# Attention sums kept transposed and normalised by channel rows, in a kernel of two feed-forwards around an attention

## The chip, the cores and the metric

One core of a Trainium2 chip runs the whole program. The metric is the device time of one execution in microseconds; the kernel before took 2486.67 us (median of 3 runs, 2484.15 to 2492.75).

## The reference, cut to what matters

Three blocks run one after the other on x of 8 batches, 1024 positions and 256 channels: a feed-forward block (attention over positions with 4 heads, then a mixture of experts), a causal attention with 16 heads, and a second feed-forward block. The change is in the middle one:

```python
x = x + 0.5 * ffn(layernorm(x))
x = x + attn(layernorm(x))          # the change is here
x = x + 0.5 * ffn(layernorm(x))

# attn: H = 16 heads of D = 16
q, k, v = split(x @ W_attn.T + b_attn)
att = softmax(where(causal, q k^T / sqrt(D) + rel_bias, -inf))
y = att @ v                          # 8, 16, 1024, 16 -> 8, 1024, 256
return y @ W_proj.T + b_proj
```

## The kernel before, in words

The middle block has three stages. `attention_qkv` writes q and k as bf16 parts to DRAM and keeps v in `vall` (128 positions by 32 units by 8 blocks by 64 columns). `attention_core` works through 32 units (`NU`): one unit is a batch and four heads, 1024 positions. `attention_out` projects 16 groups of 512 positions (`NG`) and adds the input.

In the core the engines run staggered, each in a fixed order written out by hand. In the body of unit n, PE computes the scores of unit n+1 query by query (`scores`, 32 steps, L2006) and between them, for unit n, key-major `tile`s (36, L2023) and `weigh_v` (10 groups, L2045). DVE takes a row minimum of each score step (`minimum`, L2297) and turns the minima (`turn_low`, L2305); POOL splits them into three bf16 parts (`parts`, L2354 to L2361); SP writes those to DRAM (`rows`, L1958) and, once they have landed, loads them back as three more rows of the queries (L1962), for both halves of a unit. ACT copies the bias into the banks of the tiles (`seed`, L2203) and takes the exponential of every tile (`exps`, L2212). A tile waits for the exponential three tiles before it (one of three banks), `weigh_v(g)` for all exponentials of its group, the first exponential of a group for `weigh_v` two groups before.

`weigh_v` sums into one bank: per head 32 rows, 16 of them values, the 17th the sum of the weights, 512 positions (half a unit) in columns. ACT copies this bank to `oT` (`copy_o`, L2219). PE turns it back with four transposes into one of the two score buffers (`turn_back`, L2056), before score step 30 of the same unit and, for the second half, after score step 10 of the next. DVE then inverts the sums and multiplies (`finish`, L2310 and L2312) into `vall`, now position by position. The score buffers alternate over the 34 entries of `SEQ`, turns among them.

SP issues in order, per unit: 12 query loads (L1588), 6 key loads (L1594), 4 bias loads (L1600), the rows of half 0, four `near` bias loads (L1605, each behind four minima), the rows of half 1.

In `attention_out`, per group: POOL gathers 128x1024 from `vall` (L2414), PE makes 8 transposes (L2430), ACT and DVE copy one half each (L2456, L2474), PE makes 16 matmuls of 128x256 (L2446), DVE adds the projection bias to the loaded input (L2483) and the product (L2488, two halves), ACT stores. Loads use four buffers (L2404).

Of the kernel before, what the change touches and what calls it, by code (L numbers as in the profile page):

```python
# [13 lines left out]
F32 = mybir.dt.float32  # L14
# [62 lines left out]
class Phase(ExitStack):  # L77
# [7 lines left out]
    def sb(self, name, shape, dt=F32):  # L85
        return self.enter_context(self.core.nc.sbuf_tensor(f"{self.name}_{name}", shape, dt))
# [1480 lines left out]
class Ahead:  # L1567


    def __init__(self, core, ph, qd, kd, neard, neardT):  # L1570
# [7 lines left out]
        def sem(name):  # L1578
            return core.ctx.enter_context(core.nc.semaphore("ahead_" + name))
# [297 lines left out]
def attention_core(core, pre, lowd, vall):  # L1877
# [15 lines left out]
    def step(s):  # L1893
# [3 lines left out]
    TURN_BEFORE = {30: 0, 11: 1}  # L1897
    SEQ = [x for s in range(STEPS + 1) for x in
           ([("turn", TURN_BEFORE[s])] if s in TURN_BEFORE else []) + ([("step", s)] if s < STEPS else [])]
    ROUND = len(SEQ)  # L1900

    with Phase(core, "attn") as ph:
        qst, kst, bias, biasT, vb = pre.qst, pre.kst, pre.bias, pre.biasT, pre.vb
        s_load, s_bT, s_near, s_vz, s_one, s_bz = pre.s_load, pre.s_bT, pre.s_near, pre.s_vz, pre.s_one, pre.s_bz
        probT = ph.sb("probT", [P, 2, HG, 512])
        oT = ph.sb("oT", [P, HW])
        low = ph.sb("low", [P, 2, 32])
        lowT = ph.sb("lowT", [P, 2, 32])
        lowr = ph.sb("lowr", [P, 2, 32])
        lowp = ph.sb("lowp", [P, 2, 3, 32], BF16)  # L1910
        rinv = ph.sb("rinv", [P, 2, HALF, HG])
        s_part = [ph.sem("part0"), ph.sem("part1")]
        s_lowd = [ph.sem("lowd0"), ph.sem("lowd1")]
        s_row = [ph.sem("row0"), ph.sem("row1")]
        s_fin = [ph.sem("fin0"), ph.sem("fin1")]
        (s_vb, s_lz, s_S, s_low, s_lowT, s_chain, s_ST, s_exp, s_PV, s_Osb, s_Y, s_rinv,
         s_marked, s_seed) = (
            ph.sem(x) for x in ("vb", "lz", "S", "low", "lowT", "chain", "ST", "exp", "PV", "Osb",
                                "Y", "rinv", "marked", "seed"))
        LOADS = 16 * 3 * len(Q_PARTS)  # L1920
        score = [core.ps[:, 0:2, :].rearrange("p a b -> p (a b)"), core.ps[:, 2:4, :].rearrange("p a b -> p (a b)")]
        tbank = [core.ps[:, 4 + i, :] for i in range(3)]
        obank = core.ps[:, 7, :]

        def after(n, u):

            return n + 1, (u + 1) % 3

        def before(n, u):

            return n - 1, (u + 2) % 3

        def last(n):
            return isinstance(n, int) and n == NU - 1

        block = ph.block()

        @block.sync
        def _(sp):
            def load(n, u):  # L1940
                if not under(n, 3):
                    sp.wait_ge(s_ST, NT * (n - 2))
                pre.load_queries(sp, n, u)
                pre.load_keys(sp, n, u)
                pre.load_biasT(sp, n, u)

            def near(n):

                for hh in range(HG):
                    if not under(n, 1):  # L1950
                        sp.wait_ge(s_low, STEPS * (n - 1) + STEPS // 2 + (hh + 1) * HALF)
                    pre.load_near(sp, n, hh)

            def rows(n, u, half):

                sp.wait_ge(s_part[half], n + 1)
                for quad in range(4):
                    sp.dma_start(lowd[bass.ds(n * 2 + half, 1), :, :].rearrange(  # L1958
                        "o s (c q r) -> o q c s r", q=4, r=32)[:, quad, :, :, :].rearrange("o c s r -> (o c) s r"),
                        lowp[quad * 32:quad * 32 + HALF * HG, half, :, :]).then_inc(s_lowd[half], 16)  # L1960
                sp.wait_ge(s_lowd[half], 64 * n + 64)
                sp.dma_start(qst[K6:KROWS, u, half, :, :].rearrange("s h t -> s (h t)"),  # L1962
                             lowd[bass.ds(n * 2 + half, 1), :, :].rearrange("o s t -> (o s) t")
                             ).then_inc(s_row[half], 16)

            rows(0, 0, 0)
            near(1)
            rows(0, 0, 1)

            def body(n, u):  # L1970
                if not (isinstance(n, int) and n + 2 >= NU):
                    load(n + 2, (u + 2) % 3)
                if not last(n):
                    rows(*after(n, u), 0)
                if not (isinstance(n, int) and n + 2 >= NU):
                    near(n + 2)
                if not last(n):
                    rows(*after(n, u), 1)
            thirds(NU, body)
# [585 lines left out]
```

## Time and profile before

| what | value |
|---|---|
| median of the runs | 2486.67 us |
| span of the profiled execution | 2478.3 us |
| PE, PEld busy | 2203.6 us (89%), 1303.2 us (53%) |
| DVE, ACT, POOL busy | 1930.9 us (78%), 1570.7 us (63%), 911.8 us (37%) |
| DMA | 298.78 MB, mean 121 GB/s |

The span runs from the first to the last instruction of the profiled execution; its own time is that span and what lies around it, 8.4 us if it was a median one. PE is TensorE's matmuls, PEld its weight loads, DVE VectorE, ACT ScalarE, POOL GpSimd, SPq the DMA queue of SyncE. A row of the order in time has its start, its length, the engine, the line and the tiles; behind it, in brackets, how long the engine was idle before and which engine's result ended that. Several instructions of one line that follow each other are one row (x4). The matmuls are pipelined and their ends are modelled, so a busy PE is not PE at its peak. The core runs from about 861 to 1830 us of the span, the projection from 1830 to 1904.

### The profile page before, as it was taken

Reading aid. Unit: us, or ns where it says so; the run is one execution under the profiler, and the core shown is the slowest. Engines: PE = TensorE matmul, PEld = TensorE weight load, DVE = VectorE, ACT = ScalarE, POOL = GpSimd, SP = SyncE. Lnnn points to the kernel's source line nnn. Section 1 sums busy time; section 2 is a strip of 40 time slices with the busy share of each in tenths; the row PEclk is TensorE's granted clock in tenths of the full one; section 3 lists DMA queues with packets and bytes.
Section 4 is the critical chain, followed back from the end, with each engine's and each line's share of the span. In section 5 each row is a group of like instructions: output and inputs, shape, how many; then the busy total and the mean of one; then the engine's idle time right before and its main releaser. Section 6 shows DMA issues by size and latency. Waiting matters only on the chain. (4 is left out here: it accounts for less than half of the span.)

```text
span 2478.3 us, 47227 instructions
## 1 busy us (share of the span) xinstructions
PE 2203.6 (89%) x15156; PEld 1303.2 (53%) x15156; DVE 1930.9 (78%) x5492; ACT 1570.7 (63%) x3207; POOL 911.8 (37%) x1158
## 2 busy tenths in 40 slices
PE   6999997977489899999999999999987999999473
PEld 4666665865255434444444444444456566666363
DVE  4777776489498789989889889989836577777496
ACT  2555553266244459999999999999951455554264
POOL 1587786036354400000000000000011377787266
PEclk8999998999699979999999999999998999999797
DMA  4233353866277425554444445544236023232773
GB/s 121 77 128 112 103 196 107 276 198 187 85 207 204 143 60 93 99 97 90 94 88 90 89 94 98 95 97 89 53 104 211 18 86 103 94 108 68 227 230 103
DMA packets 233752, 298.78 MB, mean 121 GB/s; under 512 B 43150, under 2 KB 181457, under 8 KB 232867
## 3 DMA queue, kind: packets, MB, share of 16 engines
q1 hardware_dynamic: 206483, 235.82, 37.5%
q0 software_dynamic: 17152, 50.49, 5.4%
q10 hardware_dynamic: 9872, 9.45, 1.2%
q8 instruction: 124, 2.03, 0.4%
q14 instruction: 121, 0.99, 0.1%
HBM read 203.36 MB, written 100.60 MB: 123 GB/s over the span
## 5 line engine op out<-in xcount | busy, mean ns | idle before, releaser
L2297 DVE CUSTOM_DVE_ANT_0 banks<-banks,ahead_bias 128x128 f32<-128x128 f32 (+7 forms) x1024 | 760.7, 777 | 93.3 <-PE banks L2006 80.1
L2212 ACT ACTIVATE attn_probT<-banks 128x512 f32<-128x512 f32 x1152 | 623.1, 608 | 71.6 <-PE banks L2023 61.1
L2006 PE MATMUL banks<-ahead_kst,ahead_qst 96*128 96x512 bf16 (+3 forms) x1536 | 425.9, 337 | 12.0 <-DVE attn_low L2297 7.2
L2023 PE MATMUL banks<-ahead_qst,ahead_kst 99*128 99x256 bf16 (+3 forms) x2176 | 394.7, 280 | 6.7 <-ACT banks L2203 1.3
L2354 POOL CAST attn_lowp<-attn_lowT 128x32 bf16<-128x32 f32 x64 | 13.4, 209 | 847.4 <-DVE attn_lowT L2305 847.4
L2045 PE MATMUL banks<-attn_probT,ahead_vb 128*32 128x256 f32 (+3 forms) x4352 | 315.5, 400 | 8.6 <-ACT attn_probT L2212 8.0
L2203 ACT COPY banks<-ahead_biasT 128x512 f32<-128x512 f32 x480 | 281.2, 611 | 16.8 <-PE banks L2061 7.1
L2006 PEld LDWEIGHTS banks<-ahead_kst,ahead_qst 96*128 96x128 bf16 x1536 | 118.9, 97 | 264.8 <-DVE attn_low L2297 175.1
L2023 PEld LDWEIGHTS banks<-ahead_qst,ahead_kst 99*128 99x128 bf16 x2176 | 180.5, 97 | 140.1 <-ACT attn_probT L2212 43.2
L441 PE MATMUL banks<-ffn_xT,winT 128*128 128x512 f32 x512 | 247.9, 607 | 4.6 <-DVE ffn_w L758 1.7
L983 POOL TENSOR_TENSOR ffn_w1T<-ffn_ring,own 128x512 f32<-128x512 f32 x128 | 134.4, 1063 | 160.8 <-PE banks L478 91.6
L1395 PE MATMUL banks<-ffn_w,ffn_xT 128*128 x576 | 146.5, 412 | 48.0 <-ACT banks L1242 47.6
L2045 PEld LDWEIGHTS banks<-attn_probT,ahead_vb 128*32 128x32 f32 x4352 | 107.5, 109 | 139.7 <-ACT attn_probT L2212 71.8
L1395 PEld LDWEIGHTS banks<-ffn_w,ffn_xT 128*128 128x128 f32 x576 | 115.8, 206 | 72.5 <-issue 55.5
L623 ACT ACTIVATE ffn_w<-banks,ffn_qk_b 128x512 f32<-128x512 f32 x64 | 44.0, 687 | 170.4 <-PE banks L441 170.4
L2297 DVE DVE_READ_ACCUMULATOR2_ANT attn_low<- 128x1 f32 x1024 | 145.0, 142 | 0.0
L973 POOL DMA_INDIRECT disp<-ffn_ring,ffn_slot x128 | 127.8, 998 | 39.2 <-issue 30.5
L752 DVE COPY ffn_ring<-banks 128x512 f32<-128x512 f32 x128 | 87.2, 681 | 55.9 <-PE banks L478 55.6
L441 PEld LDWEIGHTS banks<-ffn_xT,winT 128*128 128x128 f32 x512 | 91.2, 193 | 74.1 <-issue 63.1
L498 PE MATMUL banks<-woutT,ffn_w1T 128*128 128x264 f32 x512 | 127.7, 394 | 2.2 <-ACT banks L605 2.1
L453 PE MATMUL banks<-winT,ffn_xT 128*128 128x264 f32 x512 | 128.0, 393 | 1.0 <-DVE ffn_ring L775 1.0
L1201 POOL DMA_INDIRECT x<-ffn_ring,ffn_inv x72 | 77.4, 1075 | 127.8 <-DVE ffn_inv L1497 93.3
(262 smaller groups left out, 3910.5 us busy)
## 6 DMA issues: line engine op xcount, KB each, us to landing
ffn_ring<-disp SPq DMA_DIRECT2D x144, 257.0 KB, 3.2
ahead_qst<-qparts SPq DMA_DIRECT2D x384, 64.0 KB, 2.9
ahead_kst<-kparts SPq DMA_DIRECT2D x192, 128.0 KB, 5.2
ffn_ring<-in_L_attn_x_dram SPq DMA_DIRECT2D x32, 512.0 KB, 4.7
ffn_w<-in_L_ffn_w_dram SPq DMA_DIRECT2D x16, 1024.0 KB, 9.3
ahead_bias<-neard SPq DMA_DIRECT2D x128, 128.0 KB, 2.1
ahead_biasT<-neardT SPq DMA_DIRECT2D x128, 128.0 KB, 5.7
ffn_ring<-x SPq DMA_DIRECT2D x32, 512.0 KB, 4.7
```

The lines of the kernel that those rows point to most:

```text
L441: mm = nc.tensor.matmul(bank[QK], core.winT[:, k, j * P:(j + 1) * P], xT[:, u, k, :], start=(k == 0), stop=(k == KB - 1))
L453: mm = nc.tensor.matmul(bank[VA + t % 2][:, 0:CN], xT[:, u, k, t * P:(t + 1) * P], core.winT[:, k, 2 * C:3 * C + NE], start=(k == 0), stop ...
L498: mm = nc.tensor.matmul(bank[VA + t % 2][:, 0:CN], oT[:, k, t * P:(t + 1) * P], core.woutT[:, k, :], start=False, stop=(k == KB - 1), skip ...
L973: pool.indirect_dma_start(disp, bass.IndirectOffsetOnAxis(ap=slot[:, i:i + 1], axis=0), rb[:, n % 3, t, :], None).then_inc(s_disp[n % 3], 16)
L983: nc.gpsimd.tensor_tensor(prob[:, t % 2, :, :].rearrange("p (b j) (l i) -> p b (j l) i", b=2, i=16), over(mine, 16, 3), wide_own, ALU.mult ...
L1395: mm = nc.tensor.matmul(part, xT[:, u, k, t * P:(t + 1) * P], w12[:, k, bass.ds(e * C, C)], start=False, stop=(k == KB - 1), skip_group_ch ...
L2006: mm = nc.tensor.matmul(score[k % 2][:, a:e], qst[0:K6, u, half, hh, ii * P:(ii + 1) * P], kst[0:K6, u, hh, a:e], start=True, stop=True)
L2023: mm = nc.tensor.matmul(tbank[t % 3][:, at:at + nb * P], kst[:, u, hh, j * P:(j + 1) * P], qst[:, u, half, hh, x:x + nb * P], start=(k == ...
L2045: mm = nc.tensor.matmul(obank[32 * hh:32 * hh + 32, x:x + nb * P], vb[:, u, j, hh, :], probT[:, g % 2, i, at:at + nb * P], start=hh not in ...
L2203: nc.scalar.copy(tbank[t % 3].rearrange("p (a c) -> p a c", a=4 if len(pieces) == HG else 2), near).then_inc(s_seed, 1)
L2212: nc.scalar.activation(probT[:, g % 2, i, 0:w], tbank[t % 3][:, 0:w], ACT.Exp, scale=-1.0).then_inc(s_exp, 1)
L2297: nc.vector.tensor_tensor_reduce(out=part, in0=part, in1=bias[:, hh, T - w:T], scale=1.0, scalar=BIG, op0=ALU.add, op1=ALU.min, accum_out= ...
```

## The change

Unit sums stay transposed. `copy_o` writes the two halves of `oT` to two buffers, and SP stores each to DRAM (`od`). There are no `turn_back`s and no `finish`. When both halves have landed, SP loads the 64 value rows of the unit into `vall` as channel rows (`yT`, two units under each other in 128 rows by 1024 positions), and the 4 by 1024 sums spread over 128 partitions (`sums`, 128x32). DVE inverts those (`invert`, after step 3 of the body two units later). SP stores the inverse (`invd`) and loads it with each head's row repeated 16 times (`spread`). POOL multiplies 128x1024 in place for a pair of units (`normalise`). SP's new transfers stand at fixed places of its order: the store of the last half and of the inverse ahead of the rows of half 0, the raw rows and the sums after two near loads, the spread after the third, the store of the first half ahead of the fourth. Score buffers alternate over the 32 steps.

The projection takes its stationary operand from `yT`, so it gathers, transposes and copies nothing. It uses all eight banks, alternating by group, and eight load buffers. The last two units' inverse, raw rows and spread are moved among its loads, the last `invert` on DVE stands before group 4, the last two `normalise` on POOL at its start. The semaphores of the loads ahead are held by the core's phase.

```diff
+class Back:
+
+
+    def __init__(self, core, ph, vall, od, invd):
+        self.core, self.od, self.invd = core, od, invd
+        self.yT = vall[:, :, :, :].rearrange("p u j c -> p (u j c)")
+        self.oT = ph.sb("oT", [P, 2, T // 2], side="right")
+        self.sums = ph.sb("sums", [P, HG * T // P], side="right")
+        self.spread = ph.sb("spread", [P, T], side="right")
+
+        def sem(name):
+            return ph.sem("back_" + name)
+        self.s_Osb, self.s_inv, self.s_norm = sem("Osb"), sem("inv"), sem("norm")
+        self.s_ost = [sem("ost0"), sem("ost1")]
+        self.s_raw = [sem(f"raw{i}") for i in range(4)]
+        self.s_sums, self.s_invd, self.s_spread = sem("sums"), sem("invd"), sem("spread")
+
+    def place(self, n):
+
+        r, at = n % 2 * (P // 2), (n - n % 2) * (T // 2)
+        return slice(r, r + P // 2), slice(at, at + T)
+
+    def store(self, queue, n, half):
+        queue.wait_ge(self.s_Osb, 2 * n + half + 1)
+        queue.dma_start(self.od[n, :, half * T // 2:(half + 1) * T // 2], self.oT[:, half, :]).then_inc(self.s_ost[half], 16)
+
+    def load(self, queue, n):
+        for half in range(2):
+            queue.wait_ge(self.s_ost[half], 16 * n + 16)
+        rows, cols = self.place(n)
+        heads = self.od[n, :, :].rearrange("(h r) t -> h r t", r=32)
+        queue.dma_start(self.yT[rows, cols], heads[:, 0:AD, :]).then_inc(self.s_raw[n % 4], 16)
+        if n:
+            queue.wait_ge(self.s_invd, 16 * n)
+        queue.dma_start(self.sums[:, :], heads[:, AD, :]).then_inc(self.s_sums, 16)
+
+    def store_inverse(self, queue, n):
+        queue.wait_ge(self.s_inv, n + 1)
+        queue.dma_start(self.invd[n, :, :], self.sums[:, :]).then_inc(self.s_invd, 16)
+
+    def load_spread(self, queue, n):
+        queue.wait_ge(self.s_invd, 16 * n + 16)
+        if n >= 2:
+            queue.wait_ge(self.s_norm, n // 2)
+        queue.dma_start(self.spread[self.place(n)[0], :],
+                        over(self.invd[n, :, :], AD, 1)).then_inc(self.s_spread, 16)
+
+    def invert(self, dve, n):
+        dve.wait_ge(self.s_sums, 16 * n + 16)
+        self.core.nc.vector.reciprocal(self.sums[:, :], self.sums[:, :]).then_inc(self.s_inv, 1)
+
+    def normalise(self, pool, n):
+        pool.wait_ge(self.s_spread, 16 * n + 16)
+        for m in (n - 1, n):
+            pool.wait_ge(self.s_raw[m % 4], 16 * (m // 4) + 16)
+        cols = self.place(n)[1]
+        self.core.nc.gpsimd.tensor_tensor(self.yT[:, cols], self.yT[:, cols], self.spread[:, :],
+                                          ALU.mult).then_inc(self.s_norm, 1)
 
 
...
-        oT = ph.sb("oT", [P, HW])
...
+        def body(n, u):
+            prev, nxt, nxt2 = n >= 1, n < NU - 1, n < NU - 2
+            if nxt2:
+                load(n + 2, (u + 2) % 3)
+            if prev:
+                back.store(sp, n - 1, 1)
+            if n >= 2:
+                back.store_inverse(sp, n - 2)
+            if nxt:
+                rows(*after(n, u), 0)
+            if nxt2:
+                near(n + 2, (0, 1))
+            if prev:
+                sp.wait_ge(s_vb, n + 1)
+                back.load(sp, n - 1)
+            if nxt2:
+                near(n + 2, (2,))
+            if n >= 2:
+                back.load_spread(sp, n - 2)
+            back.store(sp, n, 0)
+            if nxt2:
+                near(n + 2, (3,))
+            if nxt:
+                rows(*after(n, u), 1)
+        thirds(NU, body)
+        back.store(sp, NU - 1, 1)
...
+        def scores(n, u, s):
+            if n or s >= 2:
+                pe.wait_ge(s_low, STEPS * n + s - 1)
...
-                if prev:
-                    turn_back(n - 1, 1, 11, n)
...
-                turn_back(n, 0, 31, n)
...
-            pe.wait_ge(s_fin[0], NU)
-            pe.wait_ge(s_fin[1], NU - 1)
-            turn_back(NU - 1, 1, 0)
...
-                if not (under(n, 1) and half == 0):
-                    act.wait_ge(s_Y, 2 * n + half)
-                nc.scalar.copy(oT[:, :], obank).then_inc(s_Osb, 1)
+        def copy_o(n, half):
+            act.wait_ge(s_PV, NGR * n + (HALF1, NGR)[half])
+            if n:
+                act.wait_ge(back.s_ost[half], 16 * n)
+            nc.scalar.copy(back.oT[:, half, :], obank).then_inc(s_Osb, 1)
...
+        def body(n, u):
+            if not last(n):
+                for s in range(STEPS):
+                    minimum(n + 1, s)
+                    if s == 3 and n >= 2:
+                        back.invert(dve, n - 2)
+                    if s == STEPS // 2 - 1:
+                        turn_low(n + 1, 0)
+                turn_low(n + 1, 1)
+            else:
+                back.invert(dve, NU - 3)
+                back.invert(dve, NU - 2)
+        thirds(NU, body)
...
+        def body(n, u):
+            if not last(n):
+                values(*after(n, u))
+            if n >= 3 and n % 2 == 0:
+                back.normalise(pool, n - 3)
+            if not last(n):
+                parts(n + 1, 0)
+            if not last(n):
+                parts(n + 1, 1)
...
+    XR = 8
...
+    @block.sync
+    def _(sp):
+        def load(n):
+            v, turns = n % XR, n // XR
+            if turns:
+                sp.wait_ge(s_store[v], 16 * turns)
+            sp.dma_start(xr[:, v, :, :], rows[n, :, :, :]).then_inc(s_load[v], 16)
+        for n in range(XR // 2):
+            load(n)
+        back.store_inverse(sp, NU - 2)
+        for n in range(XR // 2, XR):
+            load(n)
+        back.load(sp, NU - 1)
+        back.load_spread(sp, NU - 2)
+        back.store_inverse(sp, NU - 1)
+        back.load_spread(sp, NU - 1)
+        for n in range(XR, NG):
+            load(n)
+    @block.gpsimd
+    def _(pool):
+        back.normalise(pool, NU - 3)
+        back.normalise(pool, NU - 1)
+        ph.clear_past()
+    @block.tensor
+    def _(pe):
+        for n in range(NG):
+            b, first = n // 2, n % 2 * GT * P
+            pe.wait_ge(back.s_norm, NHG // 2 * (b + 1))
+            for h in range(2):
+                if n >= 2:
+                    pe.wait_ge(s_osb, 2 * n - 3 + h)
+                for t in (2 * h, 2 * h + 1):
+                    for k in range(KB):
+                        at = (b * NHG + 2 * k) * (T // 2) + first + t * P
+                        mm = nc.tensor.matmul(bank[4 * (n % 2) + h][:, (t % 2) * C:(t % 2 + 1) * C],
+                                              back.yT[:, at:at + P], core.wprojT[:, k, :],
+                                              start=(k == 0), stop=(k == KB - 1))
+                mm.then_inc(s_ops, 1)
+    @block.scalar
+    def _(act):
+        for n in range(NG):
+            act.wait_ge(s_osb, 2 * n + 2)
+            act.dma_start(outs[n, :, :, :], xr[:, n % XR, :, :]).then_inc(s_store[n % XR], 16)
+        for v in range(XR):
+            act.wait_ge(s_store[v], 16 * (NG // XR))
+    @block.vector
+    def _(dve):
+        for n in range(NG):
+            if n == 4:
+                back.invert(dve, NU - 1)
+            v = n % XR
+            dve.wait_ge(s_load[v], 16 * (n // XR + 1))
+            nc.vector.tensor_tensor(xr[:, v, :, :], xr[:, v, :, :], over(core.rows["proj"][:, :], GT, 1),
+                                    ALU.add).then_inc(s_xb, 1)
+            dve.wait_ge(s_xb, n + 1)
+            for h in range(2):
+                dve.wait_ge(s_ops, 2 * n + h + 1)
+                nc.vector.tensor_tensor(xr[:, v, 2 * h:2 * h + 2, :],
+                                        bank[4 * (n % 2) + h].rearrange("p (t c) -> p t c", t=2),
+                                        xr[:, v, 2 * h:2 * h + 2, :], ALU.add).then_inc(s_osb, 1)
```

## Rows read from the trace of the kernel before

**Rows 1.** Stage windows: PE, PEld, DVE, ACT, POOL busy (count), clock, DMA share, GB/s.
```profile
1000.00:1200.00 200.00, 196.30 (x1775) 87.43 (x1774) 179.31 (x483) 187.85 (x362) 16.56 (x63) 1.00 0.48 91
...
1830.00:1904.00 74.00, 71.07 (x384) 63.44 (x384) 55.46 (x64) 9.38 (x16) 16.58 (x16) 0.98 0.69 221
```

**Rows 2.** Waits of ACT and DVE, 1000 to 1600 us: us, times, longest.
```profile
ACT attn_probT L2212 <- PE banks L2023: 23.1, 41, 0.8
ACT attn_probT L2212 <- PE banks L2045: 6.5, 21, 0.3
...
DVE banks L2297 <- PE banks L2006: 49.9, 83, 0.8
```

**Rows 3.** ACT in order of time, one unit of the core.
```profile
1299.43 0.60 ACT L2212 ACTIVATE attn_probT<-banks 128x512 f32<-128x512 f32 x1 [0.31 <-PE banks L2045]
...
1307.12 0.59 ACT L2212 ACTIVATE attn_probT<-banks 128x512 f32<-128x512 f32 x1
...
1309.19 2.55 ACT L2212 ACTIVATE attn_probT<-banks 128x512 f32<-128x512 f32 x5 [0.34 <-PE banks L2023]
...
1321.24 2.69 ACT L2212 ACTIVATE attn_probT<-banks 128x512 f32<-128x512 f32 x5
1324.70 3.05 ACT L2212 ACTIVATE attn_probT<-banks 128x512 f32<-128x512 f32 x6 [0.78 <-PE banks L2023]
...
1328.73 0.60 ACT L2212 ACTIVATE attn_probT<-banks 128x512 f32<-128x512 f32 x1 [0.31 <-PE banks L2045]
```

**Rows 4.** DVE and PE in order of time, the same unit.
```profile
1302.64 0.73 DVE L2297 CUSTOM_DVE_ANT_0 banks<-banks,ahead_bias 128x512 f32<-128x512 f32 x1
...
1307.15 0.66 PE L2056 MATMUL banks<-ident,attn_oT 128*128 128x128 f32 x4
...
1307.76 0.59 PEld L2045 LDWEIGHTS banks<-attn_probT,ahead_vb 128*32 128x32 f32 x16 [0.19 <-ACT attn_probT L2212]
...
1323.27 1.07 PE L2045 MATMUL banks<-attn_probT,ahead_vb 128*32 128x128 f32 x24
...
1326.07 0.60 PE L2056 MATMUL banks<-ident,attn_oT 128*128 128x128 f32 x4
...
1326.52 0.38 PE L2023 MATMUL banks<-ahead_qst,ahead_kst 99*128 99x384 bf16 x2
...
1326.84 0.11 PEld L2006 LDWEIGHTS banks<-ahead_kst,ahead_qst 96*128 96x128 bf16 x2 [0.22 <-DVE attn_low L2297]
...
1327.54 1.06 PE L2045 MATMUL banks<-attn_probT,ahead_vb 128*32 128x512 f32 x8
```

**Rows 5.** Groups by line over the span: busy us, mean ns, idle before.
```profile
L953 POOL TENSOR_TENSOR ffn_ring<-ffn_ring,row_ln_g 128x1024 f32<-128x1024 f32 x30 | 65.4, 2180 | 3.2 <-ACT ffn_ring L579 3.2
...
L2310 DVE RECIPROCAL attn_rinv<-banks 128x16 f32<-128x16 f32 x64 | 16.5, 258 | 30.4 <-PE banks L2056 28.1
```

**Rows 6.** Waits of SP's queue, 1000 to 1600 us: us, times, longest.
```profile
SPq L1605 <- DVE attn_low L2297: 118.5, 46, 5.2
```

**Rows 7.** SP's DMA issues in order of time, one unit.
```profile
1317.28 1.83 SPq L1958 DMA_DIRECT2D lowd<-attn_lowp  x4
...
1323.49 7.33 SPq L1605 DMA_DIRECT2D ahead_bias<-neard  x4
```

**Rows 8.** DMA issues of the core and of the projection: KB each, us to landing.
```profile
ahead_bias<-neard SPq DMA_DIRECT2D x84, 128.0 KB, 2.2
...
proj_xr<-x SPq DMA_DIRECT2D x16, 512.0 KB, 4.3
```

**Rows 9.** The end of the core and the projection, in order of time.
```profile
1827.81 0.58 ACT L2219 COPY attn_oT<-banks 128x512 f32<-128x512 f32 x1 [0.76 <-PE banks L2045]
...
1834.69 3.62 PE L2446 MATMUL banks<-wprojT,proj_yT 128*128 128x256 f32 x16
...
1895.30 7.07 PE L2446 MATMUL banks<-wprojT,proj_yT 128*128 128x256 f32 x32
...
1902.41 0.69 DVE L2488 TENSOR_TENSOR proj_xr<-banks,proj_xr 128x512 f32<-128x512 f32 x1 [0.91 <-PE banks L2446]
```

More of the change, by code:

```diff
@@ L1874, in key_major_tiles, with attention_core @@
     return low + [[(part, near, [(h, *p) for h in hs for p in pieces]) for hs in of] for part, near, pieces, of in shapes]
-def attention_core(core, pre, lowd, vall):
+def attention_core(core, ph, pre, back, lowd, vall):
     nc = core.nc
@@ new lines, in attention_core, with after @@
+    s_row = [ph.sem("row0"), ph.sem("row1")]
+    (s_vb, s_lz, s_S, s_low, s_lowT, s_chain, s_ST, s_exp, s_PV, s_marked, s_seed) = (
+        ph.sem(x) for x in ("vb", "lz", "S", "low", "lowT", "chain", "ST", "exp", "PV", "marked", "seed"))
+    s_Osb = back.s_Osb
+    LOADS = 16 * 3 * len(Q_PARTS)
+    score = [core.ps[:, 0:2, :].rearrange("p a b -> p (a b)"), core.ps[:, 2:4, :].rearrange("p a b -> p (a b)")]
+    tbank = [core.ps[:, 4 + i, :] for i in range(3)]
+    obank = core.ps[:, 7, :]
+    def after(n, u):
+        return n + 1, (u + 1) % 3
@@ new lines, in before, with last, load, near @@
+    def before(n, u):
+        return n - 1, (u + 2) % 3
+    def last(n):
+        return isinstance(n, int) and n == NU - 1
+    block = ph.block()
+    @block.sync
+    def _(sp):
+        def load(n, u):
+            if not under(n, 3):
+                sp.wait_ge(s_ST, NT * (n - 2))
+            pre.load_queries(sp, n, u)
+            pre.load_keys(sp, n, u)
+            pre.load_biasT(sp, n, u)
+        def near(n, heads):
+            for hh in heads:
+                if not under(n, 1):
+                    sp.wait_ge(s_low, STEPS * (n - 1) + STEPS // 2 + (hh + 1) * HALF)
+                pre.load_near(sp, n, hh)
+        def rows(n, u, half):
+            sp.wait_ge(s_part[half], n + 1)
+            for quad in range(4):
+                sp.dma_start(lowd[bass.ds(n * 2 + half, 1), :, :].rearrange(
+                    "o s (c q r) -> o q c s r", q=4, r=32)[:, quad, :, :, :].rearrange("o c s r -> (o c) s r"),
+                    lowp[quad * 32:quad * 32 + HALF * HG, half, :, :]).then_inc(s_lowd[half], 16)
+            sp.wait_ge(s_lowd[half], 64 * n + 64)
+            sp.dma_start(qst[K6:KROWS, u, half, :, :].rearrange("s h t -> s (h t)"),
+                         lowd[bass.ds(n * 2 + half, 1), :, :].rearrange("o s t -> (o s) t")
+                         ).then_inc(s_row[half], 16)
+        rows(0, 0, 0)
+        near(1, range(HG))
+        rows(0, 0, 1)
+        def body(n, u):
[24 more added lines that the diff above has]
+        back.store(sp, NU - 1, 1)
@@ new lines, in attention_out, with _ @@
+    xr = ph.sb("xr", [P, XR, GT, C])
+    s_load = [ph.sem(f"load{i}") for i in range(XR)]
+    s_store = [ph.sem(f"store{i}") for i in range(XR)]
+    s_xb, s_ops, s_osb = (ph.sem(x) for x in ("xb", "ops", "osb"))
+    bank = [core.ps[:, i, :] for i in range(8)]
+    block = ph.block()
+    @block.sync
+    def _(sp):
+        def load(n):
[14 more added lines that the diff above has]
+            load(n)
```

872 lines of the change are left out of this document (336 added, 536 removed).

## The prediction

> **What bounds the kernel now.** I read the stage windows first: the change touches the attention core (968 of 2478 us) and the projection after it (74 us). In 200 us of the core PE is busy 98%, ACT 94%, DVE 90% [rows 1]. Read so, PE binds, and the transposes the change takes from PE would come off the time whole. But the busy time of a PE is modelled, so I looked next at what ACT, the engine of the exponentials, waits for. In 600 us (20.5 units of 29.30 us) it waits 23.1 + 6.5 = 29.6 us, 1.44 per unit, always for PE [rows 2]. One unit in order of time (the exponential at 1299.43 returns at 1328.73, so 29.30 is the period) has three such waits: 0.34 before 1309.19, 0.78 before 1324.70, 0.31 before 1328.73 [rows 3]. Between them ACT runs without a gap. So a unit lasts ACT's own 27.9 us plus these three waits, and the question for the core is which of them the change takes away. All three come out of a closed loop between ACT and PE, so I followed each back.
>
> *Wait A, 0.34.* The exponential after it needs a tile that stands on PE behind weigh_v(1). That starts at 1307.76, and its weight load waited for ACT: it needs the exponential that began at 1307.12 and takes 0.59, to 1307.71 [rows 3, 4]. The transposes of turn_back(n-1,1) run from 1307.15 for 0.66 us, to 1307.81 [rows 4]: they fill time in which PE would wait for that exponential anyway. Without them weigh_v(1) starts at the same 1307.76. Wait A stays.
>
> *Wait B, 0.78.* weigh_v(6) starts 1323.27 and takes 1.07 [rows 4], and the tile behind it lets ACT on at 1324.70; ACT had finished its five exponentials at 1321.24 + 2.69 = 1323.93 [rows 3]. No transposes stand here: turn_back(n,0) comes 1.4 us later. Wait B stays.
>
> *Wait C, 0.31.* The exponential at 1328.73 needs weigh_v(7), PE's from 1327.54 for 1.06 us [rows 4]. Between tile 32 and weigh_v(7) stand the transposes of turn_back(n,0) (1326.07), tile 33 (1326.52), and a score that waited 0.22 us for DVE before 1326.84 [rows 4]. Here the transposes are in the way.
>
> The projection is bound otherwise: PE is busy 71 of 74 us [rows 1]. Its first product starts at 1834.69, 6.3 us after the core's last copy (1827.81 + 0.58 = 1828.39), the last DVE addition ends at 1902.41 + 0.69 = 1903.10 [rows 9].
>
> **The change, part by part.** The sum is made against the profiled execution (span 2478.3); the median of the runs, 2486.67, is 8.4 longer, which lies around the span, and I leave it as it is.
>
> *turn_back and finish go.* Only wait C pays. Tile 33 needs the third of the six exponentials that began at 1324.70; six take 3.05 us [rows 3], so at 0.48 us apart the third ends near 1326.3 and PE can have tile 33 at 1326.33 instead of 1326.52: 0.19. The score behind it no longer waits for a buffer that DVE held (0.22); with the steps shifted by one it needs an earlier minimum. Only 0.1 of that comes on top, as the rest ran beside tile 33. So weigh_v(7) ends 0.29 earlier; the bounds are 0.19 and the wait itself, 0.31. 31 units by 0.29 is **9.0 us**. DVE's share of a turn (a reciprocal of 0.258 [rows 5] and a multiplication) ended no wait of ACT and gives nothing else.
>
> *invert on DVE, after step 3.* 128x32 is not in the trace; 128x16 takes 0.258 [rows 5], so between 0.26 and 0.52, and I take 0.36. It costs nothing: DVE idles 49.9 us in 20.5 units for PE [rows 2], 2.4 per unit, and loses the turns besides. But DVE is in order: all later minima stand behind its wait for the sums, PE's scores behind those, tiles behind the scores. That is the slower rival below.
>
> *SP: six transfers more per unit.* An issue costs 0.46 (four in 1.83 [rows 7]), so 2.8 us, and the first two stand ahead of the lowd rows, whose landing SP waits for: about 0.8 more while 256 KB drain. Together 3.6. SP idles 118.5 us in 20.5 units before the near transfers, 5.8 per unit [rows 6], so it hides; were the cover gone, up to 2 us per unit at the tiles that wait for rows(n+1,1). The stores' data was copied long before, and ACT's copy waits for a store one unit old: nothing.
>
> At 221 GB/s the DMA share is 0.69 [rows 1], so 320 GB/s at most, and by that 256 KB drain in 0.8 us. The raw rows and the spread inverse have four heads as their outermost dimension. The Trainium skill (DMA: Bandwidth & Descriptors, Rules for kernel authors) says that an outermost dimension of c below 16 confines a DMA to at most c engines. As an estimate by that page, which no row here shows, four of 16 engines need 3.3 us for each; the sums behind the raw rows then land just when DVE asks for them. By the row the sum stays 2463, by the page too, but without a margin: it speaks for the slower rival.
>
> *POOL multiplies 16 pairs.* A 128x1024 product takes 2.18 [rows 5]; POOL is busy 17 of 200 us in the core [rows 1]. Behind its wait for the spread stands parts(n+1,0), which has nothing to do before DVE's step 16. Nothing; at worst it slows DVE beside it, inside DVE's idle time.
>
> *Projection.* The copies on POOL, the 128 transposes and the copies on ACT and DVE go; the first product follows the barrier. I put it 0.9 us after the last copy: SP issues one store (0.46), and I give the barrier as much again. 32 products without transposes between them took 7.07 us [rows 9], so a group 3.45 and 16 groups 55.4; DVE's and ACT's parts fit beside (DVE is busy 55 us now, with copies that go [rows 1]). The last addition ends 0.8 after the last product (1902.37 to 1903.10 [rows 9]). But DVE stops before group 4 for the last unit's sums. These stand in the queue behind eight loads of 512 KB and the raw rows, and beside three or four stores. At 320 GB/s the 4.2 MB take 13 us, four stores 5 to 6, the raw rows 1 to 3: landed about 21 after the first issue (a single load lands in 4.3 [rows 8]). PE can go on to group 6, at 20.8, and needs group 4's first half drained, 2.3 us after the sums: a stall of 3, between 0 and 6. So 0.9 + 55.4 + 3 + 0.8 = 60.1 against 1903.10 - 1828.39 = 74.7: **14.6 us**, between 11 and 18. Later transfers (inverse, spread, the last product on POOL) are done by about 32 us, group 14 needs them at 51. The granted clock has a mean of 0.98 in this stage [rows 1], so it is at its lower level, 1.2 GHz, for a moment now; if it is so at the new entry, up to 1.7 us go back.
>
> Semaphore clears on POOL are a few more, beside waiting; tables, loads and ffn are untouched. Sum: 9.0 + 14.6 = 23.6; span 2454.7, time 2486.67 - 23.6 = **2463**.
>
> **The rivals.**
>
> *PE binds (2433).* If PE's 98% is real, both turns come off each unit: 0.66 + 0.60 [rows 4] by 31 is 39; with the projection 53.6. For it: the busy share [rows 1]. Against it: weigh_v(1) waits for ACT while the transposes run.
>
> *The core gives nothing (2472).* Some other release is late by the 0.29 (DVE's invert and POOL's product fall in the steps before wait A). Only the projection gains, 11 to 15.
>
> *Late sums, slower (2508).* invert(n-2) waits in order on DVE for a transfer that is the eighth or so behind SP's row wait. SP reaches the near transfers at 1323.49 [rows 7], with the change some 1.7 later (two issues and the drain of the part on SP); near, near and raw at 0.46 put the sums' issue at 1326.6. Landings of 2.2 (128 KB) to 4.3 us (512 KB) [rows 8] give 1328.8 to 1330.9. DVE ends step 3 at 1302.64 + 0.73, one unit later 1332.4 [rows 4]: 1.5 to 3.6 us to spare, and some 0.5 more inside DVE's idle time. If queueing behind raw rows and stores uses that up, each us beyond costs 30 us. At 1.5 us late: 45 - 23.6, so 21 slower. It decides from 0.8 us per unit (23.6 over 30), that is sums that land 7.1 us after their issue (5.8 to the end of step 3, 0.5, 0.8). Late lowd rows would do the same, with the same price.
>
> *The change moves nothing (2486).* Loop kept, and the projection turns out bound by transfers: 16.8 MB at the 221 GB/s of now are 76 us. Against it: the share was only 0.69.
>
> **How the numbers follow.** Forecast 0.55 (2463, by itself 2459 to 2470: 0.19 to 0.31 of wait C, projection 11 to 18); PE binds, or half of it, 0.13; the core gives nothing 0.15; nothing moves 0.05; late sums 0.12. No change is within 0.3%, 7.5 us, 2479 to 2494: about what a measurement of this kernel can tell. Faster: 0.55 + 0.13 + most of the 0.15, 0.80; same 0.09; slower 0.11. The range goes up to the start kernel and down through most of "PE binds": 2438 to 2487; outside stay the slower rival and half of "PE binds", 0.18.
>
> **What would show it.** In the changed profile: ACT's waits per unit A 0.34 and B 0.78 still there, C near 0, period 29.0; weigh_v(1) still waiting for ACT. The reciprocal of 128x32 at 0.36 with no idle time before it for a DMA; SP still waiting for DVE before its last near transfer. Projection: first product about 1 us after the last copy, groups 3.45 apart, one stall near group 6. It would be wrong if the period came to 28 or below (PE bound after all) or if DVE waits for the sums, or PE for the lowd rows, in every unit.

## The result and the profile after

The changed kernel takes 2534.1 us (median of 4 runs, 2530.2 to 2535.2), the kernel before beside it 2488.2 us (4 runs, 2484.2 to 2492.8). The ratio is 1.0195, with a 95% interval of 1.0177 to 1.0213: 46 us slower, where 2463 was forecast and where the range ended at 2487. All times here are of runs in the faster of two states; one run of the kernel before, 2648 us at a granted clock of 0.82, shows the slower one and is left out.

Of the profiled executions (span 2528.4 after, 2478.3 before) the 50 us are: core, from the start of its first exponential to the start of its last, 994.0 us after against 937.4, so 56.6 lost; projection, from the end of the core's last copy to the end of the last addition, 61.8 against 74.7, so 12.9 won; the rest, about 6 us, lies in the stages before and behind, which the change doesn't touch.

So the projection went about as forecast and the core the other way. The same two windows as in [rows 1] (columns as there):

```profile
1000.00:1200.00 200.00, 184.53 (x1622) 78.94 (x1614) 161.62 (x428) 177.21 (x340) 22.55 (x62) 0.96 0.58 122
1887.50:1949.40 61.90, 57.46 (x256) 49.62 (x256) 40.36 (x49) 0.04 (x1) 4.71 (x2) 0.97 0.86 281
```

In the core PE, DVE and ACT are less busy than before, ACT 177 of 200 us where it was 188; only POOL, which now multiplies, has a little more to do, and the granted clock has fallen from 1.00 to 0.96. None of these engines has become the bound; something makes them wait. The waits from 1000 to 1600 us (engine, line, what it waited for; us, times, longest), the view of [rows 2]:

```profile
ACT attn_probT L2247 <- PE banks L2075: 60.9, 70, 1.9
...
DVE proj_sums L1658 <- DMA proj_sums<-od: 30.5, 18, 3.1
...
PEld banks L2075 <- DMA ahead_qst<-lowd: 7.9, 9, 2.0
```

ACT waits 60.9 us where it waited 29.6 [rows 2], and waits for transfers are new: DVE for the sums, PE for the lowd rows. POOL waits for the spread too (45.0 us, 10 times), but behind that it still waits 473.6 us for DVE's minima, so it has time to spare. All these transfers are SP's, so the next view is the waits of SP's queue over the same 600 us (first the kernel before, one line that the rows ahead of the prediction don't hold; then after):

```profile
SPq L1962 <- DMA lowd<-attn_lowp: 121.5, 42, 6.1
```

```profile
SPq L2012 <- DMA lowd<-attn_lowp: 191.8, 38, 7.4
SPq L2008 <- POOL attn_lowp L2386: 15.3, 17, 1.1
SPq L1605 <- DVE attn_low L2332: 12.6, 27, 3.0
```

SP's idle time, its wait for DVE ahead of the near transfers, was 5.8 us per unit [rows 6] and is 0.65 (12.6 us in 600/31.1 = 19.3 units). Its wait for lowd to land has grown from 5.9 to 9.9 us per unit. SP's queue is in order, so every transfer behind that wait goes out later. The DMA issues of the same stretch (KB each, median us to landing) say it of the transfers themselves. Near landed in 2.2 us before [rows 8], lowd in 2.4 (first line, the kernel before; then after):

```profile
lowd<-attn_lowp SPq DMA_DIRECT2D x164, 3.0 KB, 2.4
```

```profile
ahead_bias<-neard SPq DMA_DIRECT2D x76, 128.0 KB, 3.3
...
lowd<-attn_lowp SPq DMA_DIRECT2D x155, 3.0 KB, 4.6
```

Why lowd, 3 KB, lands so late is to be seen in SP's issues in order of time. First unit 1, in which the raw sums are loaded but no spread yet, then a unit in the middle:

```profile
947.48 0.64 SPq L1640 DMA_DIRECT2D attention_vall<-od  x1
...
953.28 1.73 SPq L2008 DMA_DIRECT2D lowd<-attn_lowp  x4
956.03 0.25 SPq L2012 DMA_DIRECT2D ahead_qst<-lowd  x1
```

```profile
1320.71 0.54 SPq L1640 DMA_DIRECT2D attention_vall<-od  x1
1321.30 0.51 SPq L1643 DMA_DIRECT2D proj_sums<-od  x1
...
1322.43 0.53 SPq L1653 DMA_DIRECT2D proj_spread<-invd  x1
...
1325.40 1.72 SPq L2008 DMA_DIRECT2D lowd<-attn_lowp  x4
1332.64 0.25 SPq L2012 DMA_DIRECT2D ahead_qst<-lowd  x1
```

Between the end of the last lowd issue and the load of the rows lie 1.02 us in the first and 5.52 us in the second. And while SP stands there, the DMA engines are almost empty (windows of 1 us, columns as above):

```profile
1327.00:1328.00 1.00, 0.00 (x0) 0.00 (x0) 0.43 (x2) 1.00 (x3) 0.00 (x0) 1.00 0.31 98
1328.00:1329.00 1.00, 0.77 (x8) 0.38 (x12) 0.95 (x5) 0.94 (x3) 0.00 (x0) 1.00 0.27 100
1329.00:1330.00 1.00, 1.00 (x17) 0.38 (x16) 0.88 (x4) 0.97 (x2) 0.00 (x0) 0.72 0.24 82
1330.00:1331.00 1.00, 1.00 (x11) 0.58 (x7) 0.20 (x1) 0.04 (x1) 0.01 (x1) 0.50 0.21 68
```

A share of 0.24 of sixteen engines is four engines. The trace's packet records of the core agree: the 4 KB packets of the raw sums and of the spread (64 rows each) are in flight four at a time at most (a fifth now and then comes from elsewhere). With 0.16 us for such a packet at the median and 0.21 at the mean of 1000 to 1600 us, 64 packets on four engines take 2.6 to 3.3 us by themselves, twice per unit. The Trainium skill (DMA: Bandwidth & Descriptors, Rules for kernel authors) says that an outermost dimension of c below 16 confines a DMA to at most c engines. The trace agrees: the outermost dimension of both is the four heads, and four packets are in flight.

The packet records also tie lowd to these transfers. Between 950 and 1750 us there are 25 units with a spread, and in every one the load of the second half's rows goes out 2.14 to 2.32 us after the last 4 KB packet has ended, though the wait since the last lowd issue varies from 1.87 to 7.39 us. In the unit shown that packet ends at 1330.46 and lowd's last 64-byte packet at 1331.56. So lowd lands when the narrow transfers are through. The records name no engine; that lowd's pieces queue on the same four is inferred from this.

The windows show one thing more: at 1327 PE does nothing at all, and then its clock is granted at half, 1.2 GHz.

### The profile page after: what moved, and what is told of

The parts are those of the page before. It is cut to its first block and busy times, and to the rows that moved or that the text cites. A ratio compares the mean times of both kernels' runs of the same rounds, so it can differ in the third digit from the quotient of the medians.

```text
span 2528.4 us, 46546 instructions
## 1 busy us (share of the span) xinstructions
PE 2188.3 (87%) x14772; PEld 1274.5 (50%) x14772; DVE 1879.9 (74%) x5380; ACT 1568.4 (62%) x3191; POOL 932.7 (37%) x1158
## 5 line engine op out<-in xcount | busy, mean ns | idle before, releaser
L2058 PE MATMUL banks<-ahead_kst,ahead_qst 96*128 96x512 bf16 (+3 forms) x1536 | 433.4, 343 | 56.4 <-DVE attn_low L2332 53.5
L2075 PE MATMUL banks<-ahead_qst,ahead_kst 99*128 99x256 bf16 (+3 forms) x2176 | 405.3, 286 | 22.3 <-DMA ahead_qst<-lowd 13.8
L2097 PE MATMUL banks<-attn_probT,ahead_vb 128*32 128x256 f32 (+3 forms) x4352 | 331.2, 416 | 9.6 <-ACT attn_probT L2247 8.1
L2075 PEld LDWEIGHTS banks<-ahead_qst,ahead_kst 99*128 99x128 bf16 x2176 | 186.5, 100 | 165.1 <-ACT attn_probT L2247 58.0
L973 POOL DMA_INDIRECT disp<-ffn_ring,ffn_slot x128 | 127.2, 994 | 39.2 <-issue 30.5
L441 PEld LDWEIGHTS banks<-ffn_xT,winT 128*128 128x128 f32 x512 | 91.8, 194 | 74.6 <-issue 63.7
```

The costliest lines, as they stand in the source:

```text
L441: mm = nc.tensor.matmul(bank[QK], core.winT[:, k, j * P:(j + 1) * P], xT[:, u, k, :], start=(k == 0), stop=(k == KB - 1))
L973: pool.indirect_dma_start(disp, bass.IndirectOffsetOnAxis(ap=slot[:, i:i + 1], axis=0), rb[:, n % 3, t, :], None).then_inc(s_disp[n % 3], 16)
L2058: mm = nc.tensor.matmul(score[s % 2][:, a:e], qst[0:K6, u, half, hh, ii * P:(ii + 1) * P], kst[0:K6, u, hh, a:e], start=True, stop=True)
L2075: mm = nc.tensor.matmul(tbank[t % 3][:, at:at + nb * P], kst[:, u, hh, j * P:(j + 1) * P], qst[:, u, half, hh, x:x + nb * P], start=(k == ...
L2097: mm = nc.tensor.matmul(obank[32 * hh:32 * hh + 32, x:x + nb * P], vb[:, u, j, hh, :], probT[:, g % 2, i, at:at + nb * P], start=hh not in ...
```

## The experiments

**Theory.** The raw sums and the spread each hold four DMA engines. What SP issues behind them, lowd above all, lands late; SP loses its idle time, and then the lowd rows and the sums come late for PE and DVE. **Rivals**: B, six issues more fill SP, whatever they carry; C, DVE's in-order wait for the sums is what costs; D, the extra bytes.

In the table, the two waits are SP's mean time per unit from the end of a half's last lowd issue to the load of its rows (950 to 1750 us of each trace); "to its before" is the difference to the median of the kernel before, run beside it.

| run | first half, us | second half, us | time, us | to its before, us | ratio (95%) |
|---|---|---|---|---|---|
| before | 4.46 | 1.13 | | | |
| the change | 4.67 | 5.05 | 2534.1 | +45.9 | 1.0195 (1.0177 to 1.0213) |
| e1_wide | 4.18 | 1.04 | 2459.0 | -24.8 | 0.9905 (0.9889 to 0.9922) |
| e2_tiny | 4.11 | 1.05 | 2463.4 | -20.4 | 0.9922 (0.9906 to 0.9939) |
| e3_late | 4.50 | 4.66 | 2531.3 | +47.4 | 1.0198 (1.0178 to 1.0218) |
| e4_raw_narrow | 4.38 | 2.45 | 2477.5 | -6.8 | 0.9973 (0.9959 to 0.9987) |
| e5_spread_narrow | 4.62 | 3.61 | 2484.1 | -0.2 | 1.0007 (0.9989 to 1.0025) |
| e6_spread_last | 7.79 | 3.39 | 2569.3 | +85.0 | 1.0330 (1.0296 to 1.0365) |
| e7_six_more | 4.50 | 1.70 | 2471.3 | -13.0 | 0.9936 (0.9913 to 0.9959) |
| e8_before_four | 3.80 | 2.17 | 2486.7 | +3.8 | 1.0015 (1.0003 to 1.0027) |
| e9_one_biast | 5.80 | 5.10 | 2532.3 | +49.4 | 1.0194 (1.0158 to 1.0230) |
| e10_raw_narrow_late | 4.64 | 3.18 | 2472.5 | -10.7 | 0.9962 (0.9946 to 0.9979) |

**e1_wide: the same transfers on sixteen engines.**

```diff
-        queue.dma_start(self.yT[rows, cols], heads[:, 0:AD, :])...
+        queue.dma_start(self.yT[rows, cols], heads[:, 0:AD, :].rearrange("h d t -> d h t"))...
...
-                        over(self.invd[n, :, :], AD, 1))...
+                        over(self.invd[n, :, :], AD, 0))...
```

The rows of a unit then stand channel first, so the columns of the projection's weights are put in the same order once, by POOL, ahead of their transposes.

> Edit: the raw sums and the spread inverses are listed channel first, head second, so that the outermost count of each transfer is 16 and not 4; the rows of a unit then stand in that order and the projection's weights are permuted to match. Bytes, issues, waits and their order on SP stay. Theory A (in the changed kernel the 4 KB packets of these two 256 KB transfers are in flight four at a time, 64 packets of 0.2 us by four engines, so each holds four engines for some 3.3 us, and the lowd pieces behind them land late): 4 KB packets in flight rise above four, SP's wait for the second half's lowd falls from some 5.5 us towards the 1.9 us of before, most units come back to 29.0 us, the time falls by 40 to 65 us to 2470 to 2495. Rival B (six more issues fill SP, whatever they carry): 2525 to 2535. Rival C (DVE waits in order for the sums): 2515 to 2535, since the sums land only some 2 us earlier. Rival D (the extra bytes): 2525 to 2535.

It gave 2459.0, 75 us below the changed kernel, 10 more than theory A's expectation reached, and 25 below the kernel before: of the kernels run here the fastest. B and D fall: the issues, their order and the bytes are as they were. C stays until e3, because here the sums land in time as well. SP's waits of it, and ACT's one wait for PE, 1000 to 1600 us:

```profile
SPq L2023 <- DMA lowd<-attn_lowp: 111.9, 42, 5.0
SPq L1616 <- DVE attn_low L2343: 44.5, 45, 2.4
```

```profile
ACT attn_probT L2258 <- PE banks L2086: 23.4, 42, 0.8
```

SP has 2.15 us of idle time left per unit (44.5 in 20.7). The wait for the sums and that for the rows are gone from the list. 4 KB packets are now in flight up to sixteen at a time, the load of the second half's rows goes out 3.2 to 6.0 us after the last of them instead of 2.14 to 2.32, so it no longer keeps step with them, and the lowd pieces land in 1.7 us instead of 4.6:

```profile
attention_vall<-od SPq DMA_DIRECT2D x21, 256.0 KB, 3.7
proj_spread<-invd SPq DMA_DIRECT2D x21, 256.0 KB, 4.0
lowd<-attn_lowp SPq DMA_DIRECT2D x164, 3.0 KB, 1.7
```

**e2_tiny: the same issues, hardly any bytes.**

```diff
-        queue.dma_start(self.yT[rows, cols], heads[:, 0:AD, :])...
+        queue.dma_start(self.yT[rows, cols.start:cols.start + 16], heads[:, 0:AD, 0:16])...
...
-        queue.dma_start(self.spread[self.place(n)[0], :], over(self.invd[n, :, :], AD, 1))...
+        queue.dma_start(self.spread[self.place(n)[0], 0:16], over(self.invd[n, :, 0:16], AD, 1))...
```

> Leaves out most of the computation of the raw sums and the spread: both transfers carry 16 columns of each of the 64 rows (4 KB in all in place of 256 KB), with the same number of issues, waits and places; one memset more ahead of the core. Theory A: four engines are free again, SP's wait for lowd returns to about that of before in the second half, units of 29.0 us, 2465 to 2485. Rival B (SP's issues): 2525 to 2535, nothing changes for SP. Rival C: 2500 to 2535. Rival D (bytes): the same as theory A, so this run and the one with 16 engines tell A and D apart.

2463.4, with the waits of e1 (ACT's for PE 23.5 us in 42 times), just below what A expected. On four engines, but with 64 bytes a row, the two transfers cost at most the 4 us by which this run lies above e1; and e1 has the full 512 KB on sixteen engines. So neither the four engines nor the bytes cost much by themselves: what costs is the time for which four engines are held.

**e3_late: DVE asks for the sums 8 us later.**

```diff
-                    if s == 3 and n >= 2:
+                    if s == 12 and n >= 2:
```

> Edit: DVE's reciprocal of the sums moves from after the fourth to after the thirteenth minimum of a unit, some 8 us later; the store of the inverse, which SP issues early in the next unit, keeps its place. Theory A: the waits of DVE for the sums (63.7 us in all in the changed kernel) vanish but the rows of PE still land late, so the time falls by no more than 0 to 20 us, 2514 to 2535. Rival C (the in-order wait of DVE is what costs): 2470 to 2490. Rival B and D: as A, 2515 to 2535.

2531.3, no change clear of the noise, though DVE's wait for the sums has gone. In its place, 1000 to 1600 us:

```profile
ACT attn_probT L2247 <- PE banks L2075: 58.0, 75, 2.5
...
PEld banks L2075 <- DMA ahead_qst<-lowd: 33.3, 18, 3.1
```

DVE's 30.5 us are gone, PE's wait for the lowd rows has gone from 7.9 to 33.3, and ACT loses about the same. So C falls: when one of the engines that wait on SP's queue is told to ask later, another one waits in its place.

**e4_raw_narrow, e5_spread_narrow: one transfer at a time on four engines**, starting from e1. (In both the division is by other heads' sums, as rows and inverses stand in different orders.)

```diff
 e4: raw sums     -  heads[:, 0:AD, :].rearrange("h d t -> d h t")
                  +  heads[:, 0:AD, :]
 e5: spread       -  over(self.invd[n, :, :], AD, 0)
                  +  over(self.invd[n, :, :], AD, 1)
```

> Edit to the sixteen-engine kernel (2459): the raw sums go back to head first (four engines), the spread stays on sixteen; rows and inverses then stand in different orders, so the division is by other heads' sums. The theory now: the two 4-engine transfers cost only together, since SP had 5.8 us idle per unit, the changed kernel with sixteen engines still has 2.15 (44.5 us in 20.7 units before the near transfers), and one transfer's 3.3 us is mostly drained before the second half's lowd pieces are issued some 5 us behind it; one alone then costs 0 to 0.5 us per unit: 2459 to 2475, with lowd's wait about as in the sixteen-engine kernel and the sums some 2.5 us later, inside DVE's spare time. Rival A2 (each transfer costs its share, half of 75 us): 2485 to 2505. Rival C (late sums stop DVE): DVE waits for the sums as before, 2475 to 2500 here and 2459 with the spread on four.

> The reverse: the raw sums on sixteen engines, the spread head first on four; rows and inverses again in different orders. The spread is the last large transfer ahead of the second half's lowd pieces. Theory: its 3.3 us pass on to lowd by 0 to 2 us per unit, against 2.15 us that SP has idle: 2459 to 2480. Rival A2 (its share, half of 75): 2485 to 2505. Rival C (late sums): 2459 exactly, since the sums land no later than on sixteen engines.

18 and 25 us above e1: both a little beyond the expected end, both below the share that A2 gave them, and together 43 where both at once cost 71 to 75. Each shows in the place that belongs to it, e4 at the sums and e5 at the lowd rows:

```profile
DVE proj_sums L1669 <- DMA proj_sums<-od: 17.8, 20, 1.9
```

```profile
PEld banks L2086 <- DMA ahead_qst<-lowd: 15.4, 12, 2.4
```

**e6_spread_last: the spread behind the second half's rows**, from the changed kernel.

```diff
-            if n >= 2:
-                back.load_spread(sp, n - 2)
             back.store(sp, n, 0)
...
                 rows(*after(n, u), 1)
+            if n >= 2:
+                back.load_spread(sp, n - 2)
```

> Edit to the changed kernel (2534, both transfers on four engines): SP issues the spread behind the second half's lowd rows instead of ahead of them. Issues, bytes and engines stay. Theory (lowd behind the four-engine transfers costs): lowd's wait for the second half falls by some 3 us, only the raw sums still stand ahead, 2460 to 2485. Rival (late sums stop DVE, or six issues fill SP): 2515 to 2535.

2569.3, 35 us slower than the change instead of 50 to 75 faster: this expectation missed. The second half's wait did fall, 5.05 to 3.39, but the first half's rose from 4.67 to 7.79. The spread now stands ahead of the loads of the queries, keys and biasT, 2 MB that already fill the DMA engines up to the first half's lowd (a share of 0.93 to 1.10 from 1307 to 1317 us in the changed kernel), and four engines get their 3 us in addition. What follows that wait in SP's queue, near and the raw sums, is later by as much, and DVE waits for both (1000 to 1600 us):

```profile
DVE proj_sums L1658 <- DMA proj_sums<-od: 47.5, 18, 3.9
...
DVE banks L2332 <- DMA ahead_bias<-neard: 12.3, 7, 3.7
```

Both places tried for the spread have a lowd behind them.

**e7_six_more: issues by themselves**, from e1.

```diff
...
+            for i in range(SIX):
+                sp.dma_start(more[0:1, n, i:i + 1], neard[...]).then_inc(s_more, 16)
             if nxt:
                 rows(*after(n, u), 1)
...
```

> Edit to the sixteen-engine kernel: six more transfers of 4 bytes per unit on SP, behind the last near transfer and ahead of the second half's lowd pieces, 2.8 us of issue. It prices SP's issue time by itself. Theory: SP has 2.15 us idle per unit left, so 0.65 us per unit overrun, by 31 units at most 20: 2459 to 2480. Rival B (six issues alone cost what the change lost, 75 us): 2530. If issue time is free however much there is: 2457 to 2461.

2471.3, inside the theory's range: 12 us above e1 and far from the 75 of B. But issues of 4 bytes are shorter: the six take 1.6 us per unit where 2.8 was expected, against 3.0 of the change's six, and SP still has 0.75 us idle (15.4 in 20.6 units). In the profiled execution only 6 us of the loss lie in the core. So B falls by e1 and e2, which have the change's own issues; what issues cost once the idle time is used up stays open.

**e8_before_four: the two transfers in the kernel before.**

```diff
...
                     pre.load_near(sp, n, hh)
+                    if hh in (1, 2):
+                        sp.dma_start(four[:, hh - 1, :], pre.qd[0:4 * 64, 0:2, :].rearrange(
+                            "(h r) a t -> h r (a t)", h=4)[:, 0:AD, :]).then_inc(s_four[hh - 1], 16)
...
```

> Edit to the kernel before: two transfers of 256 KB with four heads outermost, from a scratch in DRAM to a tensor that nobody reads, behind the second and third near transfer of a unit, where the change has its raw sums and spread. Turns and projection stay as before. Theory (SP's idle time is a purse): two issues of 0.5 and 3.9 us more of waiting for the second half's lowd are 4.9 us, against 5.8 us that SP has idle in the kernel before, so nothing or little, 2484 to 2500, with SP's wait for the second half's lowd up from 1.1 to some 5 us. Rival (two four-engine transfers cost by themselves what the change lost): 2540 to 2560.

2486.7, 3.8 us (0.15%): nothing that matters, as expected. But the second half's wait went only to 2.2, not to 5. The waits of SP say why:

```profile
SPq L1967 <- DMA lowd<-attn_lowp: 133.8, 41, 6.0
SPq L1605 <- DVE attn_low L2304: 77.0, 41, 4.7
```

SP still has 3.8 us of idle time per unit (77.0 in 20.5), and it lies between these transfers and lowd: the lowd issue follows the second of them by 3.3 to 6.7 us, in the change the spread by 1.6 to 3.6 (two units excepted). So here the idle time is the time in which the narrow transfers drain. In the change six issues use the same idle time. This would explain why both narrow transfers together cost more than the sum of each; that is argued, as no run of the changed kernel takes issues out between the narrow transfers and lowd.

**e9_one_biast: fewer issues in the changed kernel.** Four transfers of biasT become one of 512 KB.

```diff
-        for hh in range(HG):
-            queue.dma_start(self.biasT[:, u, hh, :], self.neardT[bass.ds(n % NHG * HG + hh, 1), ...
+        queue.dma_start(self.biasT[:, u, :, :], self.neardT[bass.ds(n % NHG * HG, HG), ...
...
```

> Edit to the changed kernel (2534, both transfers on four engines): the four transfers of biasT of a unit become one of the same bytes, so SP saves three issues of 0.46, 1.4 us per unit. Theory (SP's time in a unit is overfull by some 2 us): the time falls by up to 31 by 1.4 = 43 us, to 2490 to 2510; if the loads ahead drain no sooner, SP waits the 1.4 us more for the first half's lowd (4.7 to 6.1 us) and the time stays at 2525 to 2535. Rival (late transfers cost whatever SP does): 2525 to 2535 with the first half's wait still at 4.7.

2532.3, no change: the second of the two cases that the theory named. SP came to the first half's lowd 1.4 us earlier and waited 1.1 us longer for it (4.67 to 5.80), which fits loads ahead that are bound by the DMA engines and not by the issues.

**e10_raw_narrow_late: e4 with the late reciprocal.**

> Edit to the kernel of e4_raw_narrow (raw sums on four engines, spread on sixteen, 18 us above the sixteen-engine kernel; the division is by other heads' sums here too): the reciprocal moves from after the fourth to after the thirteenth minimum. In e4 DVE waits 17.8 us in 20 times for the sums and PE never for the lowd rows. Theory (there the late sums are the cost): DVE's wait goes and the time comes back to 2459 to 2466. Rival (SP's longer wait for lowd, 1.6 us per unit, is the cost): 2472 to 2482, as in e4.

2472.5, some 4 us below e4 (each beside its kernel before), and inside the rival's range: the theory that late sums are e4's cost misses. DVE's wait is gone, and PE waits for the lowd rows instead, 9.6 us in 10 times, the trade of e3 in small.

**What SP's idle time accounts for.** Take the waits of a run above those of e1 (5.22 us per unit, both halves), less the 2.15 us that e1 has idle, by 31 units. The waits are those of one execution, so they belong beside the core of that execution, less e1's (930.0 us from the start of the first exponential to the end of the last). The profiled execution of e4 is the fastest of its ten, 11 us below their median.

| run | by the waits, us | core above e1's, us |
|---|---|---|
| the change | 73 | 65 |
| e3_late | 55 | 60 |
| e4_raw_narrow | 0 | 11 |
| e5_spread_narrow | 27 | 28 |
| e6_spread_last | 118 | 109 |
| e9_one_biast, with 1.4 saved | 66 | 62 |
| e10_raw_narrow_late | 14 | 12 |

They agree within 11 us. This is bookkeeping: where SP has hardly any idle time left, what it issues and waits for is the unit. It says that SP's queue is full, and not why lowd lands late; that is shown by e1, e2, e4 and e5.

## Why the prediction was wrong, point by point

- *The failing step is SP's.* "About 0.8 more while 256 KB drain. Together 3.6", and "so it hides". The issues were put at 2.8 and take 3.0 us. The drain of 0.8 was put at the first half's lowd, behind the store of the last half; the raw sums and the spread ahead of the second half's lowd were put at nothing. In the changed kernel the wait for lowd grew by 4.1 us per unit over both halves (9.72 against 5.59 in the table), 3.9 of it in the second, where the sum had nothing. 3.0 + 4.1 = 7.1 against 5.8 idle, of which 0.65 stayed unused: 2.0 us per unit too much, and the unit grew from 29.3 to 31.2. With sixteen engines it hides: e1 uses 5.8 - 2.15 = 3.65 us. That this is close to the 3.6 of the sum is partly luck, as the waits for lowd fell by 0.4 there (5.22 against 5.59) where the sum added 0.8; the unit, shorter by 0.3, and slower issues of the other loads make up the rest.
- *The narrow transfers were seen and charged in the wrong place.* The prediction put 3.3 us on four engines for each of the two, as an estimate by the Trainium skill (DMA: Bandwidth & Descriptors, Rules for kernel authors). The trace agrees: the packets give 2.6 to 3.3. The 3.3 was weighed for the sums behind the raw rows and not for the lowd pieces behind both, and so the sum was left at 2463.
- *The slower rival* had the price about right and the place half right. ACT waits 60.9/19.3 - 23.4/20.7 = 2.0 us per unit longer than in e1; at 30 us for each microsecond that is 61, less 23.6, so 37 slower; measured 46. It named DVE's wait for the sums, which stands in the profile, but e3 shows that the time stays without it; the sentence behind it, late lowd rows, names what holds SP. It got 0.12.
- *Wait C and the period.* Right once both transfers are on sixteen engines: in e1 the unit is 29.03 us (forecast 29.0, before 29.31), and ACT's waits are 23.4 us in 42 times, waits A and B alone [rows 2]. The core wins 8.0 us there (forecast 9.0). In the changed kernel only 4 of the last 30 units reach 29.1 or less, three of them the first three; the mean is 31.2.
- *invert and POOL.* The reciprocal of 128x32 takes 0.351 us (forecast 0.36), and a pair 2.36 on POOL (2.18 of [rows 5]). "No idle time before it for a DMA", given as the sign that the step is right, failed: 63.7 us over the span, and from 1000 to 1600 us DVE waits 18 times in 19.3 units, the sign that was given for being wrong.

```profile
L1658 DVE RECIPROCAL proj_sums<-proj_sums 128x32 f32<-128x32 f32 x32 | 11.2, 351 | 63.7 <-DMA proj_sums<-od 63.7
```

- *Projection.* 61.8 us where 60.1 was worked out, a gain of 12.9 (14.6; bounds 11 to 18). In order of time, as in [rows 9]:

```profile
1886.96 0.58 ACT L2254 COPY proj_oT<-banks 128x512 f32<-128x512 f32 x1 [0.76 <-PE banks L2097]
1888.34 7.83 PE L2460 MATMUL banks<-wprojT,attention_vall 128*128 128x256 f32 x35 [1.45 <-PEq L2535]
```

```profile
1909.87 0.35 DVE L1658 RECIPROCAL proj_sums<-proj_sums 128x32 f32<-128x32 f32 x1 [6.71 <-DMA proj_sums<-od]
```

The first product starts 0.8 us after the copy's end (0.9), the groups follow 3.45 apart, the last unit's sums come 22.3 us in (21), and PE then loses 4.8 us (3, bounds 0 to 6). With sixteen engines PE loses 0.9 there and the stage is 57.9 us, a gain of 16.8.
- *PE binds* falls: with both turns gone the period is 29.03, not 28.

## What to carry to other kernels

Before a transfer is put on a busy in-order queue, ask how many DMA engines it runs on and what stands behind it on those, not only how many bytes it has: here a dimension of 16 outermost in place of 4, with the same bytes and issues, is worth 71 to 75 us. An idle wait of the issuing engine can be the cover for new issues and the time in which the transfers ahead of it drain; don't count it for both. And if a wait disappears and the time stays, look at the queue that both the old and the new wait hang on.

## What was not expected of the hardware

A transfer of 3 KB landed 3 us later in the median (4.6 against 1.7 us), and in the stretch shown the DMA engines as a whole were at a share of 0.21 to 0.31 meanwhile: the share of sixteen engines doesn't show a queue on four. The clock fell as well: after PE had stood from 1326.76 to 1328.23 it was granted 0.72 and then 0.50, and the core's mean went from 1.00 to 0.96; what part of the 56.6 us that is, the runs don't separate.
